# Value projections of an attention, in two blocks of two tiles instead of four single tiles

### What is the reference?

```python
def xattn(x, context, w_q, w_k, w_v, w_o, b_o):      # x (4,512,256), context (4,1024,192), fp32
    q, k, v = x @ w_q, context @ w_k, context @ w_v  # split into 16 heads of 64
    sim = einsum('bhid,bhjd->bhij', q, k) * 64 ** -0.5
    attn = softmax(sim, axis=-1)
    return einsum('bhij,bhjd->bhid', attn, v) @ w_o + b_o
x = x + xattn(layernorm(x), ctx_768, ...)   # layer 0
x = x + experts0(layernorm(x))
x = x + xattn(layernorm(x), ctx_768, ...)   # layer 1
x = x + experts1(layernorm(x))
```

### What was edited?

In each segment that projects values, the four tiles stood singly behind `qk` blocks 1, 3, 5 and 7. Now two tiles (the first bank) stand behind block 1 and two (the second bank) behind block 4. The waits inside `project_values`, its matmuls and all other engines' programs are the same; the argument that selects tiles is gone.

```diff
--- before.py
+++ after.py
@@ -611,17 +611,15 @@
                                           (w_lo[:, WQ[k]], xnT_hi[:, k, rows])]
                             split_product(bank(PLACE["Q"]), terms).then_inc(sem["qproj"], 1)
 
-                        def project_values(pair, n, tiles=(0, 1)):
+                        def project_values(pair, n):
 
                             b = 2 * pair // HP
-                            if n == 0 and 0 in tiles:
+                            if n == 0:
                                 pe.wait_ge(sem["wlov"], pair + 1)
                                 if 2 * pair % HP == 0 and b > 0:
                                     pe.wait_ge(sem["clo"], 2 * b)
                             i = 2 * pair - 2 + n // 2
-                            if 0 not in tiles:
-                                pass
-                            elif i < 0:
+                            if i < 0:
                                 if n >= 2:
                                     pe.wait_ge(sem["vc"], n - 1)
                                 elif n == 0:
@@ -633,14 +631,13 @@
                             else:
                                 pe.wait_ge(sem["norm"], i)
                             dst = bank(PLACE["VA" if n % 2 == 0 else "VB"])
-                            for t in tiles:
+                            for t in range(2):
                                 cols = slice((2 * n + t) * P, (2 * n + t + 1) * P)
                                 hi, lo, hl = (c[:, b % 2, cols] for c in (ctx_hi, ctx_lo, ctx_hl))
                                 last = split_product(dst[:, t * 2 * P:(t + 1) * 2 * P],
                                                      [(hi, wv[:, 0, WV[0]]), (hi, wv[:, 1, WV[0]]), (lo, wv[:, 0, WV[0]]),
                                                       (hl, wv[:, 0, WV[1]]), (hl, wv[:, 1, WV[1]])])
-                            if 1 in tiles:
-                                last.then_inc(sem["vproj"], 1)
+                            last.then_inc(sem["vproj"], 1)
 
                         def score(i, qt):
                             par = i % 2
@@ -726,10 +723,16 @@
                             transpose_max(i)
                             if i + 1 < SEGMENTS:
                                 queries(i + 1)
-                            for p in range(8):
+                            qk(i, 0)
+                            qk(i, 1)
+                            if pair < PAIRS:
+                                project_values(pair, n)
+                            for p in range(2, 5):
                                 qk(i, p)
-                                if p % 2 == 1 and pair < PAIRS:
-                                    project_values(pair, n + p // 4, (p // 2 % 2,))
+                            if pair < PAIRS:
+                                project_values(pair, n + 1)
+                            for p in range(5, 8):
+                                qk(i, p)
                             if i > 0:
                                 for half in range(2):
                                     output(i - 1, half)
```

### What does the profiler show before the change?

One profiled execution on the slowest core, in us unless ns is written; L12 is line 12 of the kernel. 1 busy time (PEld: TensorE's weight loads), 2 busy tenths in 40 slices (PEclk: granted clock), 3 DMA queues, 4 the chain that ended last, 5 costly groups with the idle time before them and its releaser, 6 DMA issues. The chain is left out here.

```text
span 2750.9 us, 37259 instructions
## 1 busy us (share of the span) xinstructions
PE 2561.0 (93%) x13254; PEld 1784.2 (65%) x13254; DVE 2076.5 (75%) x2464; ACT 1288.5 (47%) x1776; POOL 1513.4 (55%) x1132
## 2 busy tenths in 40 slices
PE   4999999999999599999999689999999999987895
PEld 3656566666656378888888555656666665645684
DVE  5787878787877577777777668787878787766695
ACT  3545555555555333333333354545555554533384
POOL 2777776877787411111111157778787777770245
PEclk9999999999999799999999789999999999997997
DMA  3211211221211110000000022121212121105112
GB/s 109 56 52 43 68 47 52 58 56 45 65 51 45 45 35 23 23 23 23 28 23 17 18 81 55 44 67 44 56 50 60 43 55 51 45 18 206 43 50 88
DMA packets 60160, 141.65 MB, mean 51 GB/s; under 512 B 8448, under 2 KB 21632, under 8 KB 59008
## 3 DMA queue, kind: packets, MB, share of 16 engines
q1 hardware_dynamic: 55184, 132.73, 16.7%
q0 software_dynamic: 1536, 4.20, 0.5%
q10 hardware_dynamic: 3312, 3.02, 0.3%
HBM read 79.36 MB, written 10.22 MB: 33 GB/s over the span
## 5 line engine op out<-in xcount | busy, mean ns | idle before, releaser
L382 POOL TENSOR_TENSOR L0a_psums<-L0a_psums,L0a_probs 128x512 f32<-128x512 f32 x384 | 489.4, 1310 | 6.0 <-ACT L0a_probs L439 3.0
L382 POOL TENSOR_TENSOR L1a_psums<-L1a_psums,L1a_probs 128x512 f32<-128x512 f32 x384 | 489.2, 1310 | 4.6 <-ACT L1a_probs L439 1.6
L516 DVE TENSOR_REDUCE L1a_row_max<-psum 128x2 f32<-128x2048 f32 x128 | 293.6, 2293 | 75.4 <-PE psum L656 74.4
L516 DVE TENSOR_REDUCE L0a_row_max<-psum 128x2 f32<-128x2048 f32 x128 | 293.6, 2294 | 73.8 <-PE psum L656 72.8
L873 POOL TENSOR_TENSOR L0e_w_lo<-L0e_raw,L0e_w_hi 128x768 fp32r<-128x768 f32 x34 | 63.7, 1873 | 497.0 <-ACT L0e_w_hi L887 497.0
L439 ACT ACTIVATE L0a_probs<-psum 128x1024 f32<-128x1024 f32 x256 | 256.3, 1025 | 80.1 <-PE psum L680 79.8
L439 ACT ACTIVATE L1a_probs<-psum 128x1024 f32<-128x1024 f32 x256 | 256.3, 1025 | 78.8 <-PE psum L680 78.5
L927 DVE SCALAR_TENSOR_TENSOR xres<-psum,L0e_weights_of,xres 128x256 f32<-128x256 f32 x544 | 225.6, 477 | 22.5 <-PE psum L1100 21.9
L694 PE MATMUL psum<-L1a_probs,L1a_v 128*64 128x512 f32 x1024 | 242.1, 605 | 0.0
L694 PE MATMUL psum<-L0a_probs,L0a_v 128*64 128x512 f32 x1024 | 240.4, 601 | 0.0
L1086 PE MATMUL psum<-xnT_hi,L0e_w_hi 128*128 128x512 f32 x544 | 214.1, 394 | 5.1 <-DVE L0e_hid L935 5.0
(11 more groups left out here) (357 smaller groups left out, 6126.1 us busy)
## 6 DMA issues: line engine op xcount, KB each, us to landing
L0a_k_hs<-L0a_k_st SPq DMA_DIRECT2D x64, 256.0 KB, 3.7
L1a_k_hs<-L1a_k_st SPq DMA_DIRECT2D x64, 256.0 KB, 3.6
L0a_raw<-in_attention SPq DMA_DIRECT2D x35, 384.0 KB, 3.0
L1a_raw<-in_attention SPq DMA_DIRECT2D x35, 384.0 KB, 3.0
L0e_raw<-in_experts SPq DMA_DIRECT2D x34, 384.0 KB, 3.0
L1weights<-in_sorted SPq DMA_DIRECT2D x2, 6144.0 KB, 18.1
L0a_q_hh<-L0a_q_hh SPq DMA_DIRECT2D x64, 128.0 KB, 2.3
L1a_q_hh<-L1a_q_hh SPq DMA_DIRECT2D x64, 128.0 KB, 2.3
```

Of the source, the lines that this page charges most:

```text
L382: nc.gpsimd.tensor_tensor(psums[:, h, :], a, probs[:, h, kv, :], ALU.add).then_inc(sem["acc"], 1)
L516: nc.vector.reduce_max(row_max[:, qt, 0:2 * 32].rearrange("p (h n) -> p h n", h=2)[:, :, 0], psum[:, 0:4 * BANK].rearrange("p (h k) -> p h ...
```

### How long did it take before?

| | |
|---|---|
| median of 3 executions | 2755.18 us (2752.58 to 2755.79) |
| profiled execution | 2752.58 us, span 2750.9 us |
| TensorE matmuls busy | 2561.0 us, 93% of the span |
| VectorE, GpSimd, ScalarE busy | 75%, 55%, 47% |
| granted TensorE clock, mean of the run | 0.966 of full |
| exponentials, L439, each layer | 256 of 1025 ns |
| score blocks, L679 and L680, each layer | 512 + 512 matmuls, about 400 ns each |
| first exponential of two segments in a row | 505.19 and 532.22 us: a period of 27.03 us |

### What did the forecast say?

TensorE's work and short queue waits were taken to bound the attention. Per head pair 0.56 + 0.55 replace 0.52, 0.59 us more, 0.65 with the drained pipeline; 60 x 0.65 = 39 us gives 2794 us, 8 in 10 between 2776 and 2803.

### Faster or slower?

The edit cost 1.3% of the run time.

| | before | after |
|---|---|---|
| median | 2755.14 us (2752.58 to 2755.79, 4 runs) | 2789.94 us (2788.51 to 2791.82, 4 runs) |
| ratio after / before | | 1.0129, 95% interval 1.0111 to 1.0146 |
| profiled execution | 2752.58 us, span 2750.9 us | 2784.74 us, span 2783.1 us |
| granted TensorE clock, mean of the run | 0.966 | 0.967 |
| first exponential of two segments in a row | 505.19, 532.22: 27.03 us | 515.00, 542.60: 27.60 us |

The kernel became slower by 34.8 us. The period of a segment grew by 0.57 us (the mean of the 29 periods behind the first of a layer from 27.05 to 27.62 us); for the 60 segments that project values that makes 60 x 0.57 = 34 us.

The account below looks back on a forecast made before the run.

Parts of the forecast that it names:

- TensorE's queue sets the time of the attention: Over the attention, TensorE is busy 199.19 of 200 us at full clock, so its work and short waits set the time.
- Block p may start once exponential p - 2 is done: Score blocks from 2 on, two PSUM slots: release 1.07 us after an exponential's start; waits 0.56 and 0.55 us replace 0.52.
- Two lumps of 1.42 us: Value tiles on TensorE, 0.71 us each, move into two lumps of 1.42 us behind blocks 1 and 4.
- 0.56 + 0.55 - 0.52 = 0.59 us per segment: TensorE per head pair: waits before blocks 4 and 7 replace the one before block 5, 0.59 us more.
- the drained pipeline: Per head pair on TensorE: raises the added time from 0.59 to 0.65 us, 60 x 0.65 = 39 us in all.
- VectorE and GpSimd shift with it but end ahead of their users: GpSimd's sums and VectorE's query copies shift too, but end ahead of their users; no time of their own given.
- The strongest way to the other side: Longer lumps give ScalarE time, so no wait comes and block 5's goes: saves 60 x 0.52 = 31 us, 2724 us; faster 0.05.

### Why was the prediction right?

The prediction said 2794 us with a range of 2776 to 2803, and slower; measured were 2789.94 us, 34.8 us above the kernel before instead of the 39 forecast.

In each segment (one batch, one pair of heads; the forecast calls it a head pair) TensorE computes eight blocks of scores, ScalarE takes their exponentials from two slots of PSUM in turn, and four value tiles of 5 matmuls stand between the blocks. The change put two tiles, a lump, behind block 1 and two behind block 4 in place of one each behind blocks 1, 3, 5 and 7.

The main cause: each of the 60 segments that project values now has two waits of TensorE for ScalarE, 0.62 us each before score blocks 4 and 7, where all but the first of each layer had one of 0.52 us before block 5, and its period went from 27.03 to 27.60 us. By the periods that is 58 x 0.57 + 2 x 0.93 = 35 us (0.93 us is what two such waits cost against none), near the measured 34.8 us.

That the two agree to a few tenths is in part luck. In the profiled executions the first exponential of the last segment of layer 1 came 37.3 us later (2451.81 and 2489.15 us), and against ten further executions of the kernel before (2752.88 us) the change costs 37.1 us. Of the 2.5 us above the sum, 1.65 us lie in the last segment but one of layer 0: behind a wait of 2.82 us for VectorE, the granted clock was 0.51 from 918.5 to 922 us in the kernel after (the lower of the two levels, 1.2 GHz), and 1.00 behind an equally long wait in the kernel before. Why it fell in one execution and not in the other stays open. The rest lies at the starts of the two layers.

- **TensorE's queue sets the time of the attention, and the change moves filler, not work.** This held. The number of instructions is the same, 37259, the granted clock was full in both (1.00 from 400 to 600 us), and all of the added time lies between the first score block and the next scores; from there to the next transposes it stayed at 13.42 us. The page "Perfetto Trace Analysis" of the Trainium skill (section Optimization Strategy) says that the same gap repeating on the engine that should be saturated can mean that there isn't enough SBUF or PSUM for the next tile. This trace agrees, with 0.52 us in each segment before and twice 0.62 us after, each ended by the exponential that frees one of two slots; the runs add that the gap can vanish with the same two slots, by where the filler stands.
- **Block p may start once exponential p - 2 is done, so filler in the wrong place makes first ScalarE and then TensorE wait.** This held, wait by wait. With two tiles behind block 1, block 2 comes later, ScalarE idles 1.10 us ahead of exponential 2 instead of 0.50, and block 4 arrives before that exponential is done. The waits were forecast as 0.56 us before block 4, none before block 5, 0.55 us before block 7; the trace shows 0.62, none and 0.62 us of idle time, which is 0.57 us each from the start at which the block was due, as the forecast counts them. A wait that ends 1.07 us after the start of its exponential was forecast; it was 1.08 us.
- **Two lumps of 1.42 us.** This term was mis-sized: a lump took 1.30 us. The forecast doubled 0.71 us, which is a tile behind a score block; a tile behind a tile takes 0.59 us. The time between two weight loads goes by the matmul ahead of the first of them, 0.12 us where it has 256 columns and 0.23 us where it has 512, so a group's first gap belongs to the group before it. In the same way the output now stands behind a score block and not behind a tile, and the scores come 1.75 us after it instead of 1.64 us. From the first value tile to the output the forecast had 9.10 us and the trace shows 8.91 us; the kernel before took 8.46 us. So 0.45 us were added up to the output and 0.11 us behind it, 0.57 us with rounding where 0.64 us came out of the forecast's steps.
- **0.56 + 0.55 - 0.52 = 0.59 us per segment, 0.65 "with the drained pipeline", 39 us in all.** Two things were wrong here. The new waits were counted from start to start, the old one as the idle time shown, which begins at the end of a load of 0.19 us; from start to start the old one is 0.47 us, and the trace has 0.57 + 0.57 - 0.47 = 0.67 us. And no run shows the 0.06 us added for the drained pipeline; it has the wrong sign. A restart after a wait is not dearer: the next weight load comes 0.11 us behind it, not 0.23, and with 0.12 us off for the one restart more, 0.55 us are left, where the period shows 0.57. The first error made the sum 0.08 us too small and the second 0.18 us too large; that they cancel in part is luck. The runs show what one wait costs, by the mean period. With no wait in these segments (two tiles together behind block 3) it was 26.69 us; with one shown as 0.62 us (two tiles together behind block 4 alone) 27.16, 0.47 more; with one of 0.52 us (the kernel before) 27.05, 0.36 more; with two of 0.62 us (the change) 27.62, 0.93 more. Each wait costs about 0.15 us less than the idle time that the profile shows.
- **VectorE and GpSimd shift with it but end ahead of their users.** This held. GpSimd's last sum of the segment ended 3.54 us ahead of the weight load that uses it, in both kernels (534.56 and 538.10 us after, 524.19 and 527.73 us before). VectorE waits 2.18 us instead of 1.57 us for the output's high part, but its addition of the output waits 1.81 us as it did before (1.80 us); the two rows of the kernel after:

```profile
519.64 1.36 DVE L528 TENSOR_TENSOR L0a_o_split<-L0a_inv,L0a_o_split 128x512 fp32r<-128x512 f32 x1 [2.18 <-ACT L0a_o_split L445]
...
525.56 1.41 DVE L536 TENSOR_TENSOR xres<-psum,xres 128x512 f32<-128x512 f32 x2 [1.81 <-PE psum L580]
```

- **The strongest way to the other side, that both waits stay away and the old one goes too.** It didn't come true for this placement, but it is real: with single tiles behind blocks 1 and 5 and two together behind block 3, the kernel took 2733.20 us against 2752.88 us of the kernel before beside it. The forecast had priced it at 31 us by the shown 0.52 us of each of 60 segments; it is worth 19.7 us, since 58 segments had the wait and it cost 0.36 us, not 0.52 (58 x 0.36 = 21 us).

Two other causes are possible, and the times speak against both. If lumps cost by themselves, each half of the change would have cost 17 us; with only the tiles behind block 4 together it cost 8.6 us, with only those behind block 1 together 36.2 us. And a lump behind block 3 made the kernel 19.7 us faster, as four single tiles behind blocks 1, 3, 4 and 6 did (18.2 us). If the later exponential 2, and what VectorE does behind it, set the time, two tiles together behind block 4 alone, which leave exponential 2 where it was, would cost nothing instead of 8.6 us, and in the kernel after the stretch from the scores to the next transposes, which waits on VectorE's maxima, would be longer, where it is 13.42 us as before. The order of the times is the order of the waits: none in these segments for the two fast kernels, one of 0.52 us, one of 0.62 us, and two for the two slow ones.

The segments that project no values show the other end. The last two of each attention have score blocks alone, and in the kernel before the first of them waits five times, four of them for 0.6 us or more. Four weight loads of its blocks, layer 0:

```profile
884.97 0.19 PEld L679 LDWEIGHTS psum<-L0a_q_hh,L0a_k_st 128*128 128x128 f32 x1 [0.61 <-ACT L0a_probs L439]
...
887.30 0.19 PEld L679 LDWEIGHTS psum<-L0a_q_hh,L0a_k_st 128*128 128x128 f32 x1 [0.61 <-ACT L0a_probs L439]
...
888.73 0.19 PEld L679 LDWEIGHTS psum<-L0a_q_hh,L0a_k_st 128*128 128x128 f32 x1 [0.66 <-ACT L0a_probs L439]
...
891.05 0.19 PEld L679 LDWEIGHTS psum<-L0a_q_hh,L0a_k_st 128*128 128x128 f32 x1 [0.62 <-ACT L0a_probs L439]
```

So the value tiles are what hides ScalarE's turn, if they stand where a turn is due: there was no wait in the segments that had them so placed, and five in a segment that had none.

### What carries over to other kernels?

Where two engines take turns over two buffers, work of a third kind is not filler to be put anywhere: write down for each block when it would be issued and when its buffer is freed, and put the filler where the first is earlier. Filler ahead of a block also delays the partner engine, so a lump can create a wait two blocks later, and an edit's halves don't add up: here one half cost 8.6 us, the other 36.2 us, and both together 34.8 us, or 37.1 us against the same executions of the kernel before as the halves. A gap that repeats in each segment, even of 0.5 us on an engine that is busy 99.6% of the time, is worth 20 us in 2753.

### What did the runs show of the hardware?

- At the full clock two weight loads in a row start 0.12 us apart where the matmul ahead of the first has 256 columns, and 0.23 us apart where it has 512. So the price of a group of matmuls depends on what stands ahead of it (a tile: 0.71 us behind a score block, 0.59 us behind a tile). In the kernel before, a value tile's last loads (256 columns) and the first three of score block 4 (512 columns):

```profile
508.63 0.31 PEld L580 LDWEIGHTS psum<-L0a_wv,ctx_hl 128*128 128x128 f32 x2
508.87 0.19 PEld L679 LDWEIGHTS psum<-L0a_q_hh,L0a_k_st 128*128 128x128 f32 x1
508.99 0.19 PEld L680 LDWEIGHTS psum<-L0a_q_lm,L0a_k_hs 65*128 65x128 f32 x1
509.22 0.19 PEld L679 LDWEIGHTS psum<-L0a_q_hh,L0a_k_st 128*128 128x128 f32 x1
```

- After a wait the second weight load comes 0.11 us behind the first instead of 0.23 us. That is 0.12 us, and 0.04 us of the idle time shown stand between two loads without any wait (0.19 us of load every 0.23 us), so an idle time that the profile shows as 0.62 us costs about 0.46 us (0.47 us by the mean periods). The first loads of score block 7 in the kernel after:

```profile
523.60 0.19 PEld L676 LDWEIGHTS psum<-L0a_q_hh,L0a_k_st 128*128 128x128 f32 x1 [0.62 <-ACT L0a_probs L439]
523.71 0.19 PEld L677 LDWEIGHTS psum<-L0a_q_lm,L0a_k_hs 65*128 65x128 f32 x1
523.94 0.19 PEld L676 LDWEIGHTS psum<-L0a_q_hh,L0a_k_st 128*128 128x128 f32 x1
```

  The page "TensorE: Matmul & The Clock Gate" of the Trainium skill (section Step-by-step: what each phase is for) says that the next tile's weights load while this tile's matmul runs. The rows agree: the second load starts at 523.71, while the block's first matmul, 0.50 us from 523.60 by its modelled end, is on its way, and TensorE takes 0.81 us to the output at 524.41 instead of the 0.94 us of a block behind a block.
